# Carried state products added to the diagonal products in one PSUM bank, with the decays multiplied into copies of C

**Profiler page.** The page is one execution under the profiler, slowest core; times in us unless marked ns, Lnnn a source line. Parts: engine busy times, 40 slices in busy tenths (PEclk is TensorE's granted clock), DMA queues, the critical chain, the costliest instruction groups (busy, mean ns, idle before and its releaser), DMA issues.

```text
span 1623.9 us, 35775 instructions
## 1 busy us (share of the span) xinstructions
PE 1598.4 (98%) x9704; PEld 1344.6 (83%) x9704; DVE 1224.1 (75%) x2334; ACT 1113.3 (69%) x2179; POOL 854.6 (53%) x560
## 2 busy tenths in 40 slices
PE   8989999999999999999999999999999999999998
PEld 7778888888888888888888888888888888888876
DVE  7888865887668874888748896588857887488855
ACT  6878935887278853888448882688627885388933
POOL 3167831777137760577507773277714776067820
PEclk9999999999999999999999999999999999999999
DMA  3254302443034420444014430244203432044301
GB/s 111 62 166 152 123 7 85 133 126 111 14 104 141 132 63 14 149 119 150 21 57 132 139 121 18 90 124 140 86 13 112 147 119 61 14 152 134 105 14 52
DMA packets 71996, 154.86 MB, mean 95 GB/s; under 512 B 8960, under 2 KB 25472, under 8 KB 71936
## 3 DMA queue, kind: packets, MB, share of 16 engines
q1 hardware_dynamic: 71936, 154.22, 30.6%
HBM read 151.57 MB, written 2.62 MB: 95 GB/s over the span
## 4 chain that ended last, share of the span: by engine, by line
PE 93%; DVE 3%; ACT 2%; issue 1%; DMA 1%; POOL 0%; DVEq 0%; SPq 0%; ACTq 0%; POOLq 0%
PE psP L448 47%; PE psD L739 21%; PE psD L676 7%; PE psX L683 6%; PE psX L639 5%; PE psX L618 3%; PE psR L456 1%; DVE hidT L1291 1%; PE psP L470 1%; DMA cs_rows<-running_sums 0%; PE psX L760 0%; ACT normed_first L821 0%; PE psX L463 0%; ACT residual L821 0%; PE psR L436 0%
## 5 line engine op out<-in xcount | busy, mean ns | idle before, releaser
L448 PE MATMUL psP<-hT_hi,wt_hid 128*128 128x512 f32 x1008 | 344.5, 403 | 0.0
L448 PE MATMUL psP<-hT_hi,wt_gate 128*128 128x512 f32 x1024 | 332.4, 395 | 4.9 <-DVE hidT L1291 4.9
L739 PE MATMUL psD<-wo_hi,yg_split 128*128 128x512 f32 x1024 | 327.2, 394 | 0.0
L1021 ACT ACTIVATE scores<-scores,neg_cs_tok 128x128 f32<-128x128 f32 x1024 | 319.0, 390 | 0.8
L1291 DVE SCALAR_TENSOR_TENSOR hidT<-psP,conv_w,hidT 128x511 f32<-128x511 f32 x378 | 282.0, 748 | 39.1 <-ACT hidT L807 14.5
L1675 POOL TENSOR_SCALAR_AFFINE_SELECT scores<-cs_rows 128x1024 f32<-128x1024 f32 x128 | 152.5, 1213 | 252.9 <-PE psD L676 193.4
L997 ACT ACTIVATE yg_split<-yg 128x512 fp32r<-128x512 f32 x128 | 79.9, 631 | 279.6 <-PE psD L739 225.0
L1706 POOL TENSOR_TENSOR hid_dt_decay<-hid_dt,decay_tok 128x384 f32<-128x384 f32 x128 | 104.0, 833 | 291.8 <-DVE hid_dt L1452 250.5
L448 PEld LDWEIGHTS psP<-hT_hi,wt_gate 128*128 128x128 f32 x1024 | 192.4, 188 | 44.6 <-DVE hidT L1291 3.2
L739 PEld LDWEIGHTS psD<-wo_hi,yg_split 128*128 128x128 f32 x1024 | 193.4, 189 | 41.5 <-DVE yg_split L1419 1.2
L448 PEld LDWEIGHTS psP<-hT_hi,wt_hid 128*128 128x128 f32 x1008 | 189.5, 188 | 37.3
(11 more groups left out here) (211 smaller groups left out, 2820.4 us busy)
## 6 DMA issues: line engine op xcount, KB each, us to landing
cs_rows<-running_sums SPq DMA_DIRECT2D x128, 512.0 KB, 5.3
decay_rows<-running_sums SPq DMA_DIRECT2D x128, 192.0 KB, 3.4
raw_hid<-in_in_proj_t SPq DMA_DIRECT2D x66, 256.0 KB, 2.6
raw_gate<-in_in_proj_t SPq DMA_DIRECT2D x64, 256.0 KB, 5.6
wo_raw<-in_out_proj_t SPq DMA_DIRECT2D x64, 256.0 KB, 3.0
residual<-in_x SPq DMA_DIRECT2D x4, 512.0 KB, 5.2
raw_b<-in_in_proj_t SPq DMA_DIRECT2D x8, 256.0 KB, 2.7
raw_c<-in_in_proj_t SPq DMA_DIRECT2D x8, 256.0 KB, 2.8
```

The lines of the kernel that those rows point to most:

```text
L448: last = pe.matmul(dst, w, h[:, a, cols], start=(n == 0), stop=(n == 3 * KD - 1))
L739: mm = pe.matmul(psD[:, m % 2], y, w[:, kt], start=(hf == 0 and n == 0), stop=(hf == 1 and n == 11))
L1021: last_i = act.activation(LM[:, h, b, c], LM[:, h, b, c], ACT.Exp, bias=nct[:, k, bass.ds(2 * t + h, 1)])
```

**Timings so far.**

| what | value |
|---|---|
| median of 3 runs | 1633.49 us (1630.98 to 1634.11) |
| the profiled execution | 1625.83 us, its span 1623.9 us |
| granted TensorE clock | 0.997 |
| PE (matmul) busy | 1598.4 us, 98% |
| VectorE (DVE) busy | 1224.1 us, 75% |
| ScalarE (ACT) busy | 1113.3 us, 69% |
| GpSimd (POOL) busy | 854.6 us, 53% |
| DMA | 154.86 MB, 95 GB/s |
| chain that ended last | PE 93%, DVE 3%, ACT 2% |

**Task.**

```python
A_cs = jnp.cumsum(Ac, axis=-1)
L = jnp.exp(segsum(Ac))
M = jnp.einsum('bcihn,bcjhn->bcijh', Ch, Bh) * jnp.transpose(L, (0, 2, 3, 4, 1))
Y_diag = jnp.einsum('bcijh,bcjhp->bcihp', M, hc)
...
Y_off = jnp.einsum('bclhn,bchpn,bhcl->bclhp', Ch, prev_states, jnp.exp(A_cs))
y = (Y_diag + Y_off).reshape(b, S, H_M, P_M)[:, :s] + D_res
...
yg = y * jax.nn.silu(gate)
```

**Change tried.** The exponential of the running sums is made once, for all heads, and written to memory. Per tile a DMA spreads each head's row over all 128 partitions into a tile CE; GpSimd multiplies C into it, once per head. The carried products then take CE in place of C, one matmul per head, and add to the diagonal products in psD. ScalarE's exponential per tile, VectorE's multiply and GpSimd's add are gone. GpSimd gates before it makes the decayed inputs of the states, and the two multiplies come last, behind the squares. In the tail the first half of B's projection goes ahead of the first output share, and one VectorE step for B's weights moves ahead of the tile's last add. In the opening, the gate's second weights are loaded earlier.

```diff
 # SyncE: decay rows
-                    sp.dma_start(ER[h * HP:(h + 1) * HP].rearrange("p b c i -> p b (c i)"),
-                                 cs_d[bass.ds(2 * t + h, 1)].rearrange("a (b c) -> a b c", b=NB)[:, :, P:]
-                                 .to_broadcast([HP, NB, (NCH - 1) * P])).then_inc(e_in, 16)
+                    sp.dma_start(CE[:, h].rearrange("p b c i -> p b (c i)"),
+                                 es_d[bass.ds(2 * t + h, 1)].rearrange("a (b c) -> a b c", b=NB)[:, :, P:]
+                                 .to_broadcast([P, NB, (NCH - 1) * P])).then_inc(e_in[h], 16)
...
+                    sp.wait_ge(t_full["D"][1], BASE["D"][1] + t + 1)
+                    apart(sp)
+                    decay_rows(t + 1)
 # TensorE: products of a tile
-                                           LM[:, h, b, c], start=True, stop=True)
-                    mm.then_inc(t_full["D"][b], 1)
+                                           LM[:, h, b, c], start=(c == 0), stop=False)
+                    mm.then_inc(diag_ok, 1)
+                for h in range(2):
+                    pe.wait_ge(ce_ok[h], t + 1)
                 for b in range(NB):
                     fill("X", b, 2)
                     for c in range(NCH - 1):
-                        k = (b * NCH + c + 1) * P
-                        mm = pe.matmul(psX[:, b, c * P:(c + 1) * P], ST[:, b, c], CT[:, k:k + P],
-                                       start=True, stop=True)
-                    mm.then_inc(t_full["X"][b], 1)
+                        for h in range(2):
+                            rows = slice(h * HP, (h + 1) * HP)
+                            mm = pe.matmul(psD[rows, b, (c + 1) * P:(c + 2) * P], ST[:, b, c, rows],
+                                           CE[:, h, b, c], start=False, stop=(c == NCH - 2))
+                    mm.then_inc(t_full["D"][b], 1)
 # TensorE: tail
-                share(0, 0)
...
-                    for b in range(NB):
-                        b_or_c(0, b)
+                    b_or_c(0, 0)
+                    share(0, 0)
+                    b_or_c(0, 1)
 # ScalarE
-                    act.activation(E[:, :, 1:NCH], ER[:], ACT.Exp).then_inc(e_ok, 1)
...
+                        act.activation(dtS[3][:, cols], dtS[4][:, cols], ACT.Exp).then_inc(es_ok, 1)
 # VectorE
+                if end:
+                    lo(raw_b, WTbc[:, 0], wtb_hi, 2 * g + 3, wtb_lo)
...
-                    dve.tensor_tensor(E[:, b, 1:NCH], E[:, b, 1:NCH],
-                                      psX[:, b, 0:(NCH - 1) * P].rearrange("p (c i) -> p c i", c=NCH - 1), ALU.mult
-                                      ).then_inc(t_free["X"][b], 1)
 # GpSimd
-            e.tensor_tensor(y4[:, :, 1:NCH], y4[:, :, 1:NCH], E[:, :, 1:NCH], ALU.add).then_inc(y_step, 1)
+        def decayed(e, t, h):
+
+            e.wait_ge(e_in[h], 16 * (t + 1))
             apart(e)
+            ce = CE[:, h].rearrange("p b c i -> p b (c i)")
+            e.tensor_tensor(ce, ce, CT[:].rearrange("p (b c) -> p b c", b=NB)[:, :, P:], ALU.mult).then_inc(ce_ok[h], 1)
...
                 if not first:
-                    state_part(pool, t - 1, s - 1)
+                    gated(pool, t - 1, s - 1, False)
...
-                if not first:
-                    gated(pool, t - 1, s - 1, False)
                 if not first:
                     squared(t - 1, s - 1, g)
+                if opening:
+                    pool.wait_ge(bc_ok, 2 * NB)
+                decayed(pool, t, 0)
+                decayed(pool, t, 1)
```

More of the change, by code:

```diff
@@ L75, in macaron @@
     cs_d = nc.dram_tensor("running_sums", [H, T], F32, kind="Internal").ap()
+    es_d = nc.dram_tensor("decays_from_chunk_start", [H, T], F32, kind="Internal").ap()
     with ExitStack() as ctx:
@@ L117, in macaron @@
         WTbc = put("wt_bc", [P, 2, 2, KD, P], F32R, at=lm_at)[0]
-        E, _ = put("decay_in", [P, NB, NCH, P], F32)
-        ER, _ = put("decay_rows", [P, NB, NCH - 1, P], F32)
+        CE, _ = put("C_decayed", [P, 2, NB, NCH - 1, P], F32)
         CT, _ = put("C_T", [P, T], F32)
@@ L196, in macaron @@
         l_full, l_free = family("tail")
-        PT = {"R": (0, 0), "P": (2, 2), "X": (3, 3), "D": (1, 1)}
+        PT = {"R": (0, 0), "P": (2, 2), "X": (2, 2), "D": (1, 1)}
         PL = {"R": (0, 0), "P": (2, 2), "X": (2, 2), "D": (4, 4)}
@@ L224, in macaron @@
         btap_ok = sem("bc_tap_made"); bconv_st = sem("bc_conv_step"); bc_ok = sem("bc_made")
-        dif_ok = sem("causal_rows_made"); e_in = sem("decay_rows_in"); e_ok = sem("decay_in_made"); exp_ok = sem("decay_exp_made")
+        dif_ok = sem("causal_rows_made"); exp_ok = sem("decay_exp_made")
         m_ok = [sem(f"scores_made_head{h}") for h in range(2)]
+        es_ok = sem("decays_from_start_made"); es_out = sem("decays_written")
+        e_in = [sem(f"decay_rows_in_head{h}") for h in range(2)]; ce_ok = [sem(f"C_decayed_head{h}") for h in range(2)]
+        diag_ok = sem("diagonal_products_made")
         xd_ok = sem("hid_dt_decay_made"); st_step = sem("state_step")
@@ L377, in _ @@
             cs_rows(0, 1)
+            sp.wait_ge(wtg_lo, 1)
+            rows(sp, raw_g, 1, rawg_in)
+            sp.wait_ge(t_full["P"][0], BASE["P"][0] + 1)
+            out_rows(0, 0)
+            sp.wait_ge(es_ok, NB)
+            sp.dma_start(es_d, dtS[3][:]).then_inc(es_out, 16)
+            sp.wait_ge(es_out, 16)
             decay_rows(0)
@@ L384, in tile @@
             def tile(t, s, g, first, end, last, opening=False):
[L385 to L391, removed]
+                if not opening:
+                    if first:
+                        sp.wait_ge(t_full["X"][0], BASE["X"][0] + 2 * t + 1)
+                    else:
+                        sp.wait_ge(wo_hi, t)
+                    apart(sp)
+                    out_rows(t, s)
                 if not last:
@@ L396, in tile @@
                         cs_rows(t + 1, h)
[L397 to L402, removed]
+                    if not opening:
+                        sp.wait_ge(wtg_lo, t + 1)
+                        apart(sp)
+                        rows(sp, raw_g, t + 1, rawg_in)
                     sp.wait_ge(wth_lo, t + 3)
@@ L405, in tile @@
                     rows(sp, raw_h, HID0 + t + 3, rawh_in)
+                    sp.wait_ge(t_full["D"][1], BASE["D"][1] + t + 1)
+                    apart(sp)
+                    decay_rows(t + 1)
             def tail(g, last):
                 if last:
-                    sp.wait_ge(t_full["X"][1], BASE["X"][1] + PT["X"][1] * TILES)
-                    sp.wait_ge(e_ok, TILES)
+                    for b in range(NB):
+                        sp.wait_ge(t_full["D"][b], BASE["D"][b] + TILES)
                     load_down(sp, 1)
@@ L654, in tile @@
                     gate(1)
+                    chunk_ends()
                     group_products()
-                    chunk_ends()
                 elif not last:
@@ L753, in squares @@
                 def squares():
-                    pe.wait_ge(y_step, Y0 + 4 * TPG * (g + 1))
+                    pe.wait_ge(y_step, Y0 + 3 * TPG * (g + 1))
                     for i in range(2):
@@ L1010, in tap_next @@
                         act.wait_ge(dh_ok, t + 1)
-                        act.wait_ge(t_full["X"][b], BASE["X"][b] + 3 * t + 1)
+                        act.wait_ge(t_full["X"][b], BASE["X"][b] + 2 * t + 1)
                         act.wait_ge(t_full["P"][b], BASE["P"][b] + 2 * t + 1)
@@ L1044, in opened @@
                     act.activation(dtS[0][:, 0:NT], dtS[4][:, P - 1::P], ACT.Exp).then_inc(dt_act, 1)
+                    for b in range(NB):
+                        cols = slice(b * S, (b + 1) * S)
+                        act.activation(dtS[3][:, cols], dtS[4][:, cols], ACT.Exp).then_inc(es_ok, 1)
                 def gate(b):
@@ L1065, in tile @@
                 decay_exp(1, 1)
-                decay_in()
                 if not last:
@@ L1076, in tile @@
                         d_hid(t + 1, s + 1)
-                act.wait_ge(y_step, Y0 + 4 * t - 2)
+                act.wait_ge(y_step, Y0 + 3 * t - 2)
                 gate(0)
@@ L1129, in tail @@
                 if not last:
-                    act.wait_ge(t_full["D"][1], BASE["D"][1] + TPG * (g + 1))
+                    act.wait_ge(diag_ok, 2 * TPG * (g + 1))
                     for q in range(2):
@@ L1135, in tail @@
                         hi((raw_b, raw_c)[q], WTbc[:, q], wtb_hi)
-                act.wait_ge(y_step, Y0 + 4 * TPG * (g + 1) - 2)
+                act.wait_ge(y_step, Y0 + 3 * TPG * (g + 1) - 2)
                 share_hi(g, 0, 1)
                 if last:
-                    act.wait_ge(y_step, Y0 + 4 * TPG * (g + 1) - 2)
+                    act.wait_ge(y_step, Y0 + 3 * TPG * (g + 1) - 2)
                     act.activation(YQ[:], YG[:, TPG - 1], ACT.Square).then_inc(y_step, 1)
@@ L1149, in tail @@
                 share_hi(g, 2, 0)
-                act.wait_ge(t_full["X"][1], BASE["X"][1] + 3 * TPG * (g + 1))
```

(42 more changed lines are left out.)

**Predicted.** TensorE was taken as the bound, busy 98% of the span and 93% of the chain. About 4 us of matmul work and 2 us at group ends, little gained back, gave 1636 us, within 1627 to 1650.

**Outcome.** The edit hardly moved the run time (+0.49%).

The kernel after takes 1638.88 us (median of 6 runs, 1637.01 to 1641.61), the kernel before 1630.73 us (6 runs beside them, 1629.05 to 1634.11). The ratio is 1.0049, 95% interval 1.0034 to 1.0065: slower by about 8 us. The profiled execution of after took 1638.40 us, its span 1636.6 us; that of before, with a span of 1623.9 us, lies some 5 us under its median, so the two traces differ by 12.7 us. The granted clock does not make the loss: executions with a mean granted TensorE clock of 0.995 took 1631.2 to 1633.2 us before (five of the 25 that stand beside the experiments) and 1638.3 to 1641.6 after (three of the six).

A forecast was written before the change was run, and what follows sets the result against it.

The forecast's parts named there:

- the kernel would come out a little slower, near 1636 us: Whole kernel: 1636 us expected, within 1627 to 1650; chances faster 0.25, same 0.38, slower 0.37.
- TensorE could gain little: TensorE, busy 98% of the span: its waits are few, only 4.9 us in all for VectorE's convolution before the gate projection.
- 4 us of matmul work: Carried products: 24 narrow records at 59 ns take 1.42 us against 1.36 for 12 wide, 0.06 more per tile, 64 tiles.
- 2 us at the group ends: End of each group: B's first projection comes straight behind the products and may wait some tenths of a microsecond each time.
- GpSimd's multiplies would be ready 0.35 us early: One tile: squares end near 566.4, two multiplies at 2.14 us end near 570.7, 0.35 us before the carried products start.
- The feared case: Strongest slower case: multiplies or decay rows 0.3 us late in 56 tiles with squares, adding 17 us, about 1650; slower 0.37.
- GpSimd's gating multiply, moved ahead of the decayed state inputs, matters only for GpSimd's own schedule: GpSimd's queue: gating that followed the decayed inputs now runs before them; squares and their sum, 4.38 us, follow until near 566.4.
- the opening about cancels: Kernel's start: the longer opening and its earlier gate load should about cancel.

**Why the prediction was close in time and missed the cause.**

The kernel became slower by 0.49%, 1638.9 us against 1630.7, and the main cause is a collision between GpSimd and VectorE in the last tile of each group of eight. The change moves GpSimd's gating multiply ahead of the decayed state inputs. There it meets VectorE's two output splits, which stand ahead of hid_dt in that tile alone. The first split takes 2.88 us instead of 0.68, hid_dt (the hidden channels times their step sizes) and the state inputs come late, TensorE waits for the chunk states and the gate projection, and the step into that tile takes 18.0 us instead of 16.6 to 17.6. With the multiply held back until the splits were made, and nothing else changed, both splits took 0.68 us again and the kernel 1632.4 us, 1.0011 of the kernel before. With the multiply cut to 8 columns in those tiles it took 1628.2 us, 0.9987 of it. So, from the ratios, 0.38% (6 us) hangs on when the multiply starts and 0.62% (10 us) on its standing there at all, more than the whole loss; the second figure also holds what GpSimd saved by the work left out. The collision is not the whole difference of the two traces: of 12.7 us, 4.2 lie between the last group's seventh tile and the end, and there 97.7 and 98.6 us remained in the two experiments, against 98.9 in the kernel after and 94.7 in the kernel before. Part of that is the wait of 1.38 us (2.74 and 2.75 in the two experiments) for GpSimd's two multiplies of C in the kernel's last tile; the rest is not taken apart.

- **That the kernel would come out a little slower, near 1636 us, and that TensorE could gain little**: right in the time, and by luck. The sum behind it was made of 4 us of matmul work and 2 us at the group ends, and had no collision in it. Added to the 1633.5 us measured before it was made, the sum gives 1639.5 us and not 1636; what should bring back the other 3.5 us is not said. Against the kernel before as measured beside it, the loss is 8 us and not 2.5.
- **That 24 narrow records would cost 0.06 us more per tile than 12 wide ones, 4 us over 64 tiles**: mis-sized. They took 1.41 us, as forecast, but the diagonal products ahead of them gave back 0.10 us (1.80 us to the next group of records instead of 1.90). Over the 47 steps that are neither the opening's, nor into a last tile, nor over a tail, the sum is 783.7 us against 782.6: 1.1 us.
- **That GpSimd's multiplies would be ready 0.35 us early**: on the right side; they were 1.07 us early in the ordinary tile read, mostly since one takes 1.86 us and not the 2.14 of the add. The feared case, 0.3 us late in 56 tiles, did not occur. Only in the last tile of the kernel, which the prediction did not look at, did the products wait for them, 1.38 us.
- **That GpSimd's gating multiply, moved ahead of the decayed state inputs, matters only for GpSimd's own schedule**: this is the step that failed. The move was seen, and its cost to GpSimd's queue added up, but not what VectorE does in the same microseconds. The seven steps came out 6.6 us longer. The trace before had the warning: in its third group a split pair of 2.93 us stood beside a GpSimd add of 2.06, in its fifth a pair of 1.29 beside an add of 3.27, and the profiled steps were 17.6 and 16.6 us. The rows read for the prediction stood right beside the slow one.
- **That group ends would cost about 2 us**: right. B's projection waits 2.5 us for VectorE's split of its weights, where it waited for nothing before, and the seven tails hold 1.6 us more.
- **That the opening about cancels**: it does so in the two traces, and one trace says little of it. The second tile's diagonal products start at 103.3 us before and at 102.5 after: the first tile's come 0.9 us later, and the step between is 18.95 us instead of 20.70. But that step took 20.33 and 18.68 in two variants of the kernel after that do not touch it, at a granted clock of 1.00 in all four. In the kernel before with one wait more it took 23.81, at a mean granted clock of 0.86.

The comparison itself moved under it. The kernel before with the same wait took 1625.6 us, 0.9978 of itself without. It too was slowed by the collision, and would be the harder kernel to beat.

The Trainium skill's page "SBUF — State Buffer", section "Who interferes with whom", states that a VectorE instruction with two SBUF inputs contends with a GpSimd instruction that reads SBUF. Its section "SBUF: two separate sides" states that the loser is blocked for the whole instruction of the other. The trace agrees: the split started 0.49 us after the multiply, ended 0.5 us after it, and the next split, with the multiply gone, took 0.68 us.

**What to carry to other kernels.**

When an instruction of GpSimd moves, lay its new stretch beside VectorE's in every kind of tile, the first and last of a loop too, and look for two-input instructions on both sides; a free stretch in GpSimd's own queue is not enough. An instruction that the change does not touch and whose mean moves in the groups (here 839 to 970 ns) is the place to look first. Where one kind of step has two lengths in one trace, find out what chooses between them before predicting from a tile.

**What was not expected of the hardware.**

- Which engine won was not read from the recorded starts. In both tiles shown of the kernel before GpSimd's add began 0.28 us ahead of the split (958.97 and 959.25; 574.19 and 574.47). In one VectorE was undisturbed and the add took 3.27 us, in the other the add took 2.06 and the split waited. The section "SBUF: two separate sides" of that page of the Trainium skill states that the one that starts first gets the port pair. The recorded starts cannot bear that out: both were recorded as started while VectorE's weight split ahead of them, itself an instruction with two SBUF inputs, still ran (to 959.34 and 574.56). What decides was not tried.
- The collision is with two inputs in SBUF, as far as these runs show. With the multiply held back, hid_dt, which reads PSUM and one SBUF tile, ran beside it in 1.29 us, as it did with the multiply gone.
- The weights' split ahead of them is stretched too, 1.14 us at 962.06 against 0.69 before, now that it starts while GpSimd's causal select is still running (to 962.66); that select has one input. With the multiply behind it held back it was stretched as well, 1.20 us, 0.54 past the end of the select. In the ordinary tile TensorE did not wait for it; in the last tile of the kernel it did, 1.0 us, where in the kernel before it had waited 1.0 us for VectorE's multiply by the decays.
